# Splitting the layernorm of the next token block into six pieces spread over hidden chunks

**Trace summary.** One profiled execution on the slowest core, in us unless ns is written; L12 is line 12 of the kernel. 1 busy time (PEld: TensorE's weight loads), 2 busy tenths in 40 slices (PEclk: granted clock), 3 DMA queues, 4 the chain that ended last, 5 costly groups with the idle time before them and its releaser, 6 DMA issues.

```text
span 4582.5 us, 60928 instructions; the slowest of 8 cores (4565.4 to 4582.5 us)
## 1 busy us (share of the span) xinstructions
PE 3589.9 (78%) x22256; PEld 2377.6 (52%) x22544; DVE 1260.7 (28%) x2998; ACT 622.6 (14%) x1056; POOL 184.8 (4%) x348
## 2 busy tenths in 40 slices
PE   6788789385987986168988787878788887878788
PEld 4344334283433434166656565656565565656566
DVE  4321321264132124153222222222222222222222
ACT  3222221101122122000001100100010011001000
POOL 0000000000000000000000000000000000000000
PEclk6899899666988998558989898989899898989899
DMA  3111211864233225775000101110111101011100
GB/s 120 60 57 63 72 58 53 167 194 120 67 97 92 67 79 158 145 201 127 28 28 33 42 19 37 38 47 19 37 38 35 31 32 43 19 37 38 42 19 10
DMA packets 275137, 306.06 MB, mean 67 GB/s; under 512 B 158229, under 2 KB 223893, under 8 KB 272026
## 3 DMA queue, kind: packets, MB, share of 16 engines
q1 hardware_dynamic: 115994, 136.42, 10.7%
q0 software_dynamic: 34944, 136.34, 9.3%
q10 hardware_dynamic: 123904, 29.40, 3.3%
HBM read 167.86 MB, written 136.31 MB: 66 GB/s over the span
## 4 chain that ended last, share of the span: by engine, by line
PE 67%; DVE 10%; ACTq 8%; issue 5%; DMA 4%; ACT 3%; another core or an unknown queue 1%; DVEq 1%; POOLq 0%; POOL 0%; SPq 0%
PE pb L1097 25%; PE pb L636 14%; PE pb L1066 13%; PE pb L574 9%; ACTq L94 8%; DVE h_st L873 2%; PE pb L797 1%; DMA h1n_stg<-s_h 1%; DVE n_t L539 1%; DMA s_h1n_lo<-lo_tok 1%; PE pb L841 1%; DVE xnT_lo L547 1%; DMA kTe<-s_kT 1%; DMA s_h<-h_st 1%
## 5 line engine op out<-in xcount | busy, mean ns | idle before, releaser
L1097 PE MATMUL pb<-hnT_hi_b,wgT 128*128 128x256 bf16 x3072 | 844.4, 275 | 16.1 <-issue 16.1
L1097 PE MATMUL pb<-hnT_lo_b,wgT 128*128 128x256 bf16 x3072 | 843.7, 275 | 0.0
L1097 PE MATMUL pb<-hnT_hi_b,wuT 128*128 128x256 bf16 x3072 | 842.7, 274 | 0.0
L1097 PE MATMUL pb<-hnT_lo_b,wuT 128*128 128x256 bf16 x3072 | 841.8, 274 | 0.0
L1066 PE MATMUL pb<-wdT_t,hmT_hi 128*128 128x512 bf16 x1344 | 436.1, 395 | 408.1 <-DVE hmT_lo L1123 399.4
L1114 DVE SCALAR_TENSOR_TENSOR g_t<-pb,g_t 128x256 f32<-128x256 f32 x384 | 163.1, 425 | 1597.8 <-ACT g_t L1110 1572.9
L1066 PE MATMUL pb<-wdT_t,hmT_lo 128*128 128x512 bf16 x1536 | 482.0, 397 | 0.0
L1110 ACT ACTIVATE g_t<-pb 128x256 f32<-128x256 f32 x384 | 147.1, 383 | 1992.1 <-PE pb L1097 1695.2
L1066 PEld LDWEIGHTS pb<-wdT_t,hmT_hi 128*128 128x128 bf16 x1536 | 150.4, 100 | 511.0 <-issue 419.4
L1097 PEld LDWEIGHTS pb<-hnT_hi_b,wgT 128*128 128x128 bf16 x3072 | 303.5, 99 | 101.3 <-issue 30.6
L1097 PEld LDWEIGHTS pb<-hnT_lo_b,wgT 128*128 128x128 bf16 x3072 | 303.2, 99 | 77.6 <-issue 6.5
(11 more groups left out here) (147 smaller groups left out, 3651.1 us busy)
## 6 DMA issues: line engine op xcount, KB each, us to landing
x_r<-x SPq DMA_DIRECT2D x32, 512.0 KB, 4.3
s_r<-r_r POOLq DMA_DIRECT2D x32, 512.0 KB, 5.2
s_v<-v_stg POOLq DMA_DIRECT2D x32, 512.0 KB, 3.3
s_qT<-qT_stg POOLq DMA_DIRECT2D x64, 256.0 KB, 2.8
s_kT<-kT_stg POOLq DMA_DIRECT2D x64, 256.0 KB, 2.7
kTe<-s_kT SPq DMA_DIRECT2D x16, 1024.0 KB, 6.9
v_p<-s_v SPq DMA_DIRECT2D x16, 1024.0 KB, 7.2
qT_c<-s_qT SPq DMA_DIRECT2D x32, 512.0 KB, 7.4
```

What stands on the lines that cost most here:

```text
L1097: hc=hc, bsl=bsl, st=st, sp=sp: e.matmul(pb[bnk][:, 0:256], wtt[:, d, hc * 128:(hc + 1) * 128], xt.ap()[:, bsl, d, :], start=st, stop=sp),
```

**Timings so far.**

- time, median of 3 runs: 4591.79 us
- time of the profiled execution: 4584.19 us
- its span on the slowest core (core 6): 4582.5 us
- spans of the 8 cores: 4565.4 to 4582.5 us
- PE busy (TensorE matmuls): 3589.9 us, 78% of the span
- DVE busy (VectorE): 1260.7 us, 28%
- ACT busy (ScalarE): 622.6 us, 14%
- mean granted TensorE clock, each die: 0.877, 0.877
- chain that ended last, PE's share: 67%
- gate and up matmuls (L1097), busy: 3372.6 us by modelled ends, four groups
- PE waits at the down matmuls (L1066) for hmT_lo, 2100 to 4500 us: 399.4 us in 29 waits, longest 16.6 us

**Task.**

```python
def _layernorm(x, axis=-1, eps=1e-5):
    m = jnp.mean(x, axis=axis, keepdims=True)
    v = jnp.var(x, axis=axis, keepdims=True)
    return (x - m) / jnp.sqrt(v + eps)

def attn(x, ln_g, ln_b, Wq, bq, Wk, bk, Wv, bv):      # 16 heads of 64
    xn = layernorm(x) * ln_g + ln_b
    q, k, v = xn @ Wq.T + bq, xn @ Wk.T + bk, xn @ Wv.T + bv
    q = softmax(q, axis=-1)                           # over a head's 64
    k = softmax(k, axis=1)                            # over the tokens
    a = jnp.einsum('bnhd,bnhl->bhdl', k, v)
    return x + jnp.einsum('bnhd,bhdl->bnhl', q, a)

def ffn(x, w_gate, w_up, w_down):
    h = silu(x @ wg.T) * (x @ wu.T)
    return h @ wd.T

x = x + attn(_layernorm(x), ...)
x = x + ffn(_layernorm(x), ...)
```

**Change tried.** The layernorm of a block is cut into three pieces for each half of 128 tokens: the load with the statistics and the square root, the normalization with the hi part, and the lo part with the two stores. The six pieces are issued at chunks 8, 10, 12, 13, 15 and 17; the transposing loads stay at chunk 20. The statistics of the two halves get columns of their own in `fstat`, which grows from 32 to 40 columns. Instructions, sizes and the order of the pieces among themselves are unchanged, and the early blocks call the pieces one after another as before.

```diff
+    def ln_pieces(b):
+        st = {}
+
+        def p_stats(tc):
+            def f():
+                tok = b * 256 + tc * 128
+                fb = 20 * tc
+                mld = P.dma("sync", h1n_stg[:, 0, :], s_h1[tok:tok + 128, :],
+                            waits=[m_h1store[(tok // T, (tok % T) // 128)]]
+                            + ln_stg["free"])
...
+                mag = P.op("vector", lambda e, fbn=fbn, fb=fb: e.bn_aggr(
+                    out=fstat[:, fb + 12:fb + 14], in_=fbn), waits=[mb1, mb2])
+                st[("sr", tc)] = P.op("scalar", lambda e, fb=fb: e.activation(
+                    out=fstat[:, fb + 14:fb + 15], in_=fstat[:, fb + 13:fb + 14],
+                    func=AF.Sqrt, bias=feps[:]), waits=[mag, m_feps])
+            return f
+
+        def p_apply(tc):
...
+                mh1n = P.op("vector", lambda e, fb=fb: e.tensor_scalar(
+                    out=h1n_stg[:, 1, :], in0=h1n_stg[:, 0, :],
...
+                st[("hi", tc)] = P.op("scalar", lambda e: e.activation(
+                    out=hi_tok[:], in_=h1n_stg[:, 1, :], func=AF.Copy),
+                    waits=[mh1n])
+                ln_stg["prev_hi"] = [st[("hi", tc)]]
...
+        def p_store(tc):
...
+                mlo = P.op("vector", lambda e: e.tensor_sub(
+                    out=lo_tok[:], in0=h1n_stg[:, 1, :], in1=hi_tok[:]),
+                    waits=[mhi])
+                mhs = P.dma("gpsimd", s_h1n_hi[tok:tok + 128, :], hi_tok[:],
+                            waits=[mhi])
+                mls = P.dma("gpsimd", s_h1n_lo[tok:tok + 128, :], lo_tok[:],
+                            waits=[mlo])
+                ln_stg["free"] = [mhs, mls]
...
+        return [p_stats(0), p_apply(0), p_store(0),
+                p_stats(1), p_apply(1), p_store(1)]
...
+        if 2 <= b + 1 < NBLK:
+            pcs = ln_pieces(b + 1)
+            ln_sched = {8: [pcs[0]], 10: [pcs[1]], 12: [pcs[2]],
+                        13: [pcs[3]], 15: [pcs[4]], 17: [pcs[5]],
+                        20: [lambda bb=b + 1: emit_hnT_loads(bb)]}
+        else:
+            ln_sched = {}
...
             flush_dn()
-            if hc == 8 and 2 <= b + 1 < NBLK:
-                emit_ffn_ln(b + 1)
-            if hc == 20 and 2 <= b + 1 < NBLK:
-                emit_hnT_loads(b + 1)
+            for f in ln_sched.get(hc, []):
+                f()
             mg1 = P.op("scalar", lambda e, gb=gb, gsl=gsl: e.activation(
```

More of the change, by code:

```diff
@@ L255, in build @@
     h1_b = A("h1_b", [128, 4, D], F32, offset=0)
-    fstat = A("fstat", [128, 32], F32, offset=192 * KB)
-    feps = A("feps", [128, 1], F32, offset=192 * KB + 128)
+    fstat = A("fstat", [128, 40], F32, offset=192 * KB)
+    feps = A("feps", [128, 1], F32, offset=192 * KB + 192)
     h1n_stg = A("h1n_stg", [128, 2, D], F32, offset=192 * KB + 256)
@@ L911, in build @@
     hb_res = [Res(), Res()]
-    def emit_ffn_ln(b):
[L914 to L956, removed]
@@ new lines, in ln_pieces, with f @@
+    def ln_pieces(b):
[7 more added lines that the diff above has]
+                            + ln_stg["free"])
+                fbn = fstat.ap()[:, fb:fb + 12].rearrange(
+                    "p (g x) -> p g x", x=6)
+                mb1 = P.op("vector", lambda e, fb=fb: e.bn_stats(
+                    out=fstat.ap()[:, fb:fb + 6],
+                    in_=h1n_stg.ap()[:, 0, 0:512]), waits=[mld])
+                mb2 = P.op("vector", lambda e, fb=fb: e.bn_stats(
+                    out=fstat.ap()[:, fb + 6:fb + 12],
+                    in_=h1n_stg.ap()[:, 0, 512:1024]), waits=[mld])
+                mag = P.op("vector", lambda e, fbn=fbn, fb=fb: e.bn_aggr(
[5 more added lines that the diff above has]
+        def p_apply(tc):
+            def f():
+                fb = 20 * tc
+                mrc = P.op("vector", lambda e, fb=fb: e.reciprocal(
+                    out=fstat[:, fb + 15:fb + 16],
+                    in_=fstat[:, fb + 14:fb + 15]), waits=[st[("sr", tc)]])
+                mnb = P.op("vector", lambda e, fb=fb: e.tensor_scalar(
+                    out=fstat[:, fb + 16:fb + 17], in0=fstat[:, fb + 12:fb + 13],
+                    scalar1=fstat[:, fb + 15:fb + 16], scalar2=-1.0,
+                    op0=OP.mult, op1=OP.mult), waits=[mrc])
+                mh1n = P.op("vector", lambda e, fb=fb: e.tensor_scalar(
+                    out=h1n_stg[:, 1, :], in0=h1n_stg[:, 0, :],
+                    scalar1=fstat[:, fb + 15:fb + 16],
+                    scalar2=fstat[:, fb + 16:fb + 17],
+                    op0=OP.mult, op1=OP.add),
+                    waits=[mnb] + ln_stg["prev_hi"])
+                st[("hi", tc)] = P.op("scalar", lambda e: e.activation(
+                    out=hi_tok[:], in_=h1n_stg[:, 1, :], func=AF.Copy),
+                    waits=[mh1n])
+                ln_stg["prev_hi"] = [st[("hi", tc)]]
+            return f
+        def p_store(tc):
+            def f():
+                tok = b * 256 + tc * 128
+                mhi = st[("hi", tc)]
+                mlo = P.op("vector", lambda e: e.tensor_sub(
[6 more added lines that the diff above has]
+                ln_stg["free"] = [mhs, mls]
+                m_h1n_store.setdefault(b, []).extend([mhs, mls])
+            return f
+        return [p_stats(0), p_apply(0), p_store(0),
+                p_stats(1), p_apply(1), p_store(1)]
@@ L958, in emit_hnT_loads @@
+    def emit_ffn_ln(b):
+        for f in ln_pieces(b):
+            f()
     def emit_hnT_loads(b, extra=()):
```

**Forecast.** TensorE was taken as the limit in the second half, at 5.22 us per iteration. Saving 14 x (18.0 - 1.5) = 231 us from the profiled 4584 us gives 4353; the forecast was 4356 us, range 4330 to 4415.

**Outcome.** The edit saved 4.5% of the run time.

The changed kernel is faster: the ratio of its runs to those of the kernel before is 0.9547, 95% interval 0.9529 to 0.9565, and the shortest execution took 4376.15 us against 4583.79 us, 207.6 us less.

What follows compares the result with a forecast made beforehand.

Steps and rivals of the forecast that it cites:

- The slack: Ahead of a chunk's Silu on ScalarE: a layernorm piece may delay it by 3.3 us before the down matmuls wait.
- The rest of the stall: Second statistics piece: store and reload take 8.1 us, pieces stand 5.2 us apart, so some 1.5 us of stall remains.
- The size of the loss: Feed-forward loop where the next layernorm is issued: about 18 us lost per block, 15.3 us of it idle TensorE, 14 blocks.
- The ways to the other side: Six pieces' table loads and waits stall 3 us each, or clock granted lower: about 4585 us; within 2% 0.06, slower 0.02.

**Why the prediction was right.**

**The cause.** In the kernel before, the whole layernorm of a block, two halves one behind the other, stood ahead of one chunk's Silu on ScalarE and of that chunk's product on VectorE. TensorE needs this product one iteration later, so all of the chain beyond some 3.3 us was TensorE's loss: on one core 14.9 us of idle per block, 16.6 us with the slower matmuls behind it, whose granted clock was 0.50 at first (1.2 GHz), after TensorE had stood idle; 16.8 us in the mean of four cores. Spread over six chunks, the same work costs 1.7 us per block, and 14 blocks x 15.1 us = 211 us is what the feed-forward loop gained on those cores (207.6 us between the shortest executions of the kernels, ratio 0.9547, interval 0.9529 to 0.9565). With the two halves issued whole but five chunks apart the loss was 2.6 us per block and the ratio 0.954; with all of it ahead of one Silu but without the reload's wait on the stores it was 11.9 us and 0.986. So it is the length of the chain ahead of one Silu that counts, and neither the small size of the pieces nor the round trip to memory alone.

**The slack: right.** The prediction let a piece delay a Silu by 3.3 us free of cost. In the trace after, the first statistics piece made it 1.7 us late and TensorE did not wait. With each half issued whole, the Silu came 4.5 us late in an ordinary block and TensorE waited 1.2 us, in another 5.1 us late and 1.8 us: delay less wait is 3.3 us both times, the slack of the prediction. The mean loss per half was 1.3 us, where 1.0 had been worked out from the slack. (The 2.5 us that the prediction read from the reciprocal to the end of the hi part were 2.6 us; nothing rests on it.)

**The rest of the stall: right in cause, and right in size as a mean.** The prediction kept 1.5 us per block for the second half's statistics, which wait for the first half's store and the reload of the same buffer. Measured were means of 1.2 to 2.1 us on four cores. The prediction took one trip of 8.1 us from lo_tok to the statistics for all blocks; on these cores the trips took 7.7 to 10.0 us, and on one core the single blocks lost 0.8 to 4.8 us. With the second half one chunk later the stall was zero in every block. The Trainium skill, in "SBUF — State Buffer", section "The DMA setup-cost knee", says that each transfer pays a roughly fixed 2 us, mostly for its completion. In this trace the last of the stores (256 KB) and the load (512 KB) stand one behind the other in the chain that ended last (start, length), both above 2 us, which agrees; what the fixed part is made of no run here shows.

```profile
3011.27 2.33 DMA s_h1n_lo<-lo_tok
3013.71 3.41 DMA h1n_stg<-s_h
```

**The size of the loss: a little too large.** The term that was off is "about 18 us are lost" per block, read from one window and multiplied by 14. On that same core (6) the 14 blocks lose 15.7 to 18.6 us, 16.7 us in the mean; the block that was read, with 18.0 us, is the second worst. Its idle was 15.3 us and its granted clock 0.73 over the 31.95 us from the gate and up matmuls of chunk 8 on. The best block of that core had 14.3 us of idle and lost 15.7 us. A window of the same length, begun at the same place in that block, reads (start:end and length, busy PE, PEld, DVE, ACT, POOL, granted clock, DMA share, GB/s):

```profile
2904.04:2935.99 31.95, 17.67 (x127) 12.57 (x127) 11.83 (x24) 6.42 (x9) 2.17 (x4) 0.79 0.27 99
```

The clock was 0.79, and in the same time TensorE did 127 matmuls where the block of the prediction did 112. With the mean of 16.8 us over four cores the sum would have been 14 x (16.8 - 1.5) = 214 us and the time about 4370 us, against 4356 us predicted; the shortest execution took 4376.15 us.

**The ways to the other side: not taken.** Each statistics piece does bring its own pair of table loads, ScalarE runs 1084 instead of 1056 instructions, but the first pair lies within the slack, and the second costs time only together with the reload's wait: with the second half one chunk later it was still there and the stall was zero. And over the feed-forward loop on core 0 the granted clock was 0.95 after and 0.92 before: with fewer rests it was granted more, not less.

**What is left.** The stall at the transposing loads is untouched, 15.0 us per block before and after (mean of four cores).

**What to carry to other kernels.**

Side work put into a loop that another engine paces is free only up to the slack of the instruction that it stands ahead of; measure that slack from the trace, and cut the side work where one piece would exceed it. A chain with a trip through memory in it wants its two ends further apart than the trip takes: 5.2 us apart was too close for a trip of 7.7 to 10.0 us, 10.4 us was just enough. And read a loss that repeats in several blocks before multiplying it.

**What was not expected of the hardware.**

Twenty-eight more table loads on ScalarE cost no time by themselves. On core 3 after the change:

```profile
L1139 ACT ACT_TABLE_LOAD x29 | 37.2, 1283 | 135.8 <-issue 133.7
L933 ACT ACT_TABLE_LOAD x28 | 35.9, 1283 | 146.9 <-DVE fstat L931 146.9
```

The Trainium skill, in "ScalarE: Activation LUTs", section "What ACT_TABLE_LOAD costs", gives 1283 ns for the load, which is the number here, and about 1380 ns of drain with it, 2.66 us per switch. The drain does not show in this trace. VectorE and ScalarE, core 3, at the first statistics piece of one block:

```profile
2990.19 0.21 DVE L931 BATCH_NORM_AGGREGATE fstat<-fstat 128x2 f32<-128x12 f32 x1
2990.53 1.28 ACT L933 ACT_TABLE_LOAD   x1 [3.56 <-DVE fstat L931]
2991.83 0.29 ACT L933 ACTIVATE fstat<-fstat,feps 128x1 f32<-128x1 f32 x1
2992.20 1.28 ACT L1139 ACT_TABLE_LOAD   x1
2993.49 0.38 ACT L1139 ACTIVATE g_t<-pb 128x256 f32<-128x256 f32 x1
```

The load began 0.13 us after the statistics were ready (2990.40 to 2990.53) and 0.08 us after the square root (2992.12 to 2992.20), and the activation followed within 0.02 us. By an estimate from that page, a drain of 1.38 us at the second load alone would have made the Silu 3.1 us late instead of 1.7; the measurement decides.

The second surprise is that in the kernel before the same instructions lose between 15.7 and 18.6 us in different blocks of one core: the idle differed (14.3 and 15.3 us in the two blocks above), and so did the granted clock in their windows (0.79 and 0.73). The trip from lo_tok to the statistics alone took 7.7 to 9.7 us there.
